# Graph attention and a mixture of experts on one core: 64-row score calls, spread blank records, and second matrices loaded in pieces

**Profiler page.** How to read it: one execution, slowest core, us unless ns; L and a number is a source line. 1 busy time by engine, 2 the same in 40 slices (tenths; PEclk the granted TensorE clock), 3 DMA queues, 4 the chain that set the end, 5 groups by cost and what they waited for, 6 DMA issues and landing times.

```text
span 5098.1 us, 107917 instructions
## 1 busy us (share of the span) xinstructions
PE 3544.9 (70%) x32051; PEld 2744.3 (54%) x32052; DVE 2943.9 (58%) x8874; ACT 1981.8 (39%) x6201; POOL 2432.3 (48%) x2696
## 2 busy tenths in 40 slices
PE   4553076777777767777777777777777777519992
PEld 1112055666666635666666654566666663519992
DVE  7776026777777742777777753577777774520001
ACT  0000054444444435444444444444444443204440
POOL 5787605555565511555666521455555550041113
PEclk9998588999999958999999976999999995659996
DMA  1000034555556614555555732455555571414553
GB/s 27 1 1 7 15 120 135 154 159 160 158 158 155 140 52 135 160 156 156 159 161 160 154 86 98 140 158 161 155 158 156 156 154 51 160 62 172 186 180 113
DMA packets 257843, 640.71 MB, mean 126 GB/s; under 512 B 58288, under 2 KB 121277, under 8 KB 250366
## 3 DMA queue, kind: packets, MB, share of 16 engines
q0 software_dynamic: 161280, 480.04, 34.7%
q1 hardware_dynamic: 96510, 160.07, 9.3%
HBM read 588.91 MB, written 51.00 MB: 126 GB/s over the span
## 4 chain that ended last, share of the span: by engine, by line
PE 37%; DMA 21%; issue 17%; POOL 4%; DVE 4%; another core or an unknown queue 1%; ACT 1%; POOLq 1%; DVEq 1%; SPq 0%; ACTq 0%
DMA arena<-kv_d,gidx 19%; PE bank L1246 7%; PE bank L1236 5%; PE bank L1223 4%; PE bank L1356 4%; PE bank L1368 4%; PE bank L1286 3%; PE bank L1213 3%; POOL arena L495 2%; PE bank L1287 2%; PE bank L1229 1%; PE bank L1208 1%; POOL tok_d L535 1%; DVE arena L755 1%
## 5 line engine op out<-in xcount | busy, mean ns | idle before, releaser
L495 POOL DMA_INDIRECT arena<-kv_d,gidx x1776 | 1714.6, 965 | 1207.2 <-PE bank L1246 696.1
L1236 PEld LDWEIGHTS bank<-qbd,kt_s 128*128 128x128 f32 x7104 | 978.6, 199 | 56.9 <-ACT kt_s L999 21.0
L1236 PE MATMUL bank<-qbd,kt_s 128*128 128x128 f32 x7104 | 975.4, 282 | 27.3 <-ACT kt_s L999 19.3
L1223 PE MATMUL bank<-ident,arena 128*128 128x128 f32 x3552 | 697.0, 291 | 417.3 <-DMA arena<-kv_d,gidx 376.2
L711 DVE TENSOR_REDUCE sc<-bank 128x32 f32<-128x512 f32 x888 | 613.8, 692 | 620.9 <-remote 279.5
L1246 PE MATMUL bank<-att,arena 128*64 128x64 f32 x14208 | 652.5, 232 | 274.8 <-DVE arena L755 209.3
L1246 PEld LDWEIGHTS bank<-att,arena 128*64 128x64 f32 x14208 | 532.2, 141 | 448.9 <-issue 420.6
L999 ACT ACTIVATE kt_s<-bank 128x512 f32<-128x512 f32 x888 | 521.8, 588 | 592.0 <-PE bank L1223 545.4
L1223 PEld LDWEIGHTS bank<-ident,arena 128*128 128x128 f32 x3552 | 416.7, 145 | 586.9 <-DMA arena<-kv_d,gidx 547.7
L736 DVE TENSOR_TENSOR att<-at_s,arena 128x256 f32<-128x256 f32 x1776 | 638.0, 421 | 83.3 <-DVE at_s L732 66.7
L473 POOL DMA_INDIRECT rec_d<-arena x391 | 451.3, 1154 | 173.7 <-issue 126.9
(11 more groups left out here) (207 smaller groups left out, 3659.4 us busy)
## 6 DMA issues: line engine op xcount, KB each, us to landing
arena<-in_pack SPq DMA_DIRECT2D x56, 1030.0 KB, 5.0
arena<-kv_d,gidx POOLq DMA_INDIRECT x1776
xin<-hid_d SPq DMA_DIRECT2D x175, 128.0 KB
kv_d<-arena SPq DMA_DIRECT2D x75, 256.0 KB, 2.0
hid_d<-arena SPq DMA_DIRECT2D x100, 128.0 KB
y_d<-arena SPq DMA_DIRECT2D x56, 128.0 KB, 3.6
rec_d<-arena POOLq DMA_INDIRECT x391
xin<-in_x SPq DMA_DIRECT2D x25, 128.0 KB
```

The source lines that it names most:

```text
L495: pool.indirect_dma_start(kv[:, t // UB, t % UB, :], None, kv_d, bass.IndirectOffsetOnAxis(gidx[:, h, t - h * HT:t - h * HT + 1], 0),).the ...
L1223: ins = pe.transpose(bank[4 + p % 2][:, o:o + P], kv[:, t // UB, t % UB, c * P:(c + 1) * P], ident[:, :])
L1236: ins = mm(bk[:, o:o + P], kt_s[:, p % 2, u, c, :], qbd[:, p % 4, u, :], start=False, stop=(c == KC - 1), skip_group_check=True)
```

**Starting point.**

| what | before |
|---|---|
| median of three runs | 5099.48 us |
| profiled execution: its own time / its span | 5100.07 us / 5098.1 us |
| mean granted TensorE clock | 0.892 |
| TensorE matmul busy | 3544.9 us (70%) |
| VectorE / ScalarE / GpSimd busy | 2943.9 (58%) / 1981.8 (39%) / 2432.3 us (48%) |
| score matmuls (L1236) | 7104, 975.4 us busy |
| score reductions (L711) | 888, 613.8 us busy |
| spread of the weights (L736) | 1776, 638.0 us busy |
| gathers (L495) | 1776; GpSimd idle before them 1207.2 us |
| gathered and other DMA | 640.71 MB, mean 126 GB/s |
| chain that ended last | PE 37%, DMA 21% (gathers 19%), issue 17% |

**Reference program.**

```python
Q = (h @ Wq.T + bq).reshape(-1, H, DH)
K = (h @ Wk.T + bk).reshape(-1, H, DH)
V = (h @ Wv.T + bv).reshape(-1, H, DH)
scores = jnp.einsum('ehd,egd->ehg', Q[src], K[tgt]) / jnp.sqrt(jnp.float32(DH))
attn = jax.nn.softmax(scores, axis=-1)
msg = jnp.einsum('ehg,egd->ehd', attn, V[tgt]).reshape(-1, HID)
msg = msg + Ee[et]
proj = msg @ Wo.T + bo
return jax.ops.segment_sum(proj, src, num_segments=n_nodes)
...
h = gelu(jnp.einsum('end,edh->enh', xe, W1) + b1[:, None, :])   # 8 experts, top 2 of them per node
y = jnp.einsum('enh,ehd->end', h, W2) + b2[:, None, :]
```

**Modification.** Four things are changed. Blank records come from a constant and point to rows spread over all nodes. The weights are spread by one VectorE instruction for four tiles, in a layout with the node ahead of the value head. The second matrices are loaded in four pieces between the feed-forward stage's steps, and their biases after two of the first expert loads. A score call over 128 rows and 128 columns becomes two over 64 rows and 64 columns: even value heads go to one bank, odd ones to another, each bank holding the four tiles of two pairs, so that both reductions of a group wait for its second pair.

```diff
-        att = sb("att", [P, 2, UB, H, W, H])
+        att = sb("att", [P, 2, UB, W, H, H])
...
-            sp.wait_ge(S.rec_blank, 2)
-            sp.dma_start(rec_d.rearrange("(p t) x -> p t x", p=P), rec[:, :, :]).then_inc(S.rec_filled, 16)
+            sp.dma_start(rec_d.rearrange("(p t) x -> p t x", p=P), A.c_blank).then_inc(S.rec_filled, 16)
...
-            sp.dma_start(w2r, A.w2).then_inc(S.w2_landed, 16)
...
-            with nc.sync.Fori(1, NG) as i:
+            for i in range(1, NG):
                 f_loads(i)
+                sp.dma_start(w2r[:, 2 * i - 2:2 * i], A.w2[:, 2 * i - 2:2 * i]).then_inc(S.w2_landed, 16)
                 f_stores(i - 1)
...
-            for p in range(MR):
-                w1_load(p)
-            sp.dma_start(b2r, A.b2).then_inc(S.w2_landed, 16)
+            w1_load(0)
+            w1_load(1)
+            sp.dma_start(b2r, A.b2).then_inc(S.wl_landed, 16)
+            w1_load(2)
+            w1_load(3)
...
                 def best(p, at):
-                    dve.wait_ge(S.score_done, at[p])
+                    r, q = p % 2, p // 2 % 2
+                    dve.wait_ge(S.score_done, at[p + 1 - r])
                     dve.tensor_reduce(
-                        sc[:, p // 2 % 2, 2 * (p % 2):2 * (p % 2) + 2], bank[p % 4][:, :].rearrange("p (t g s h) -> p t h g s", t=2, g=H, s=W),
+                        sc[:, q].rearrange("p t (c r) h -> p (t c) r h", r=2)[:, :, r, :],
+                        bank[2 * q + r][:, :].rearrange("p (x s h) -> p x h s", x=2 * UB, s=W),
                         AX.X, ALU.max).then_inc(S.score_read, 1)
...
-                    for u in range(UB):
-                        ins = dve.tensor_tensor(
-                            att[:, q, u],
-                            at_s[:, q, u].unsqueeze(2).to_broadcast([P, H, W, H]),
-                            onehot[:, ds((i * TURN + j) * UB + u, 1), :].squeeze(1).unsqueeze(1).unsqueeze(3).to_broadcast([P, H, W, H]),
-                            ALU.mult)
-                        if u % 2:
-                            ins.then_inc(S.att_ready, 1)
+                    dve.tensor_tensor(
+                        att[:, q].rearrange("p t s g h -> p t s (g h)"),
+                        at_s[:, q].rearrange("p t g h -> p t (g h)").unsqueeze(2).to_broadcast([P, UB, W, H * H]),
+                        onehot[:, ds((i * TURN + j) * UB, UB), :].unsqueeze(3).to_broadcast([P, UB, W, H * H]),
+                        ALU.mult).then_inc(S.att_ready, 2)
...
-                    bk = bank[p % 4]
-                    pe.wait_ge(S.score_read, at[p])
-                    mm(bk[:, :], ohT[:, ds(i * 2 + p // 4, 1), :].squeeze(1),
-                       maskc[:, 2 * (p % 4):2 * (p % 4) + 2, :].rearrange("p t n -> p (t n)"),
-                       start=True, stop=False, skip_group_check=True)
+                    pair = [bank[p // 2 % 2 * 2 + r] for r in range(2)]
+                    if p % 2 == 0:
+                        pe.wait_ge(S.score_read, at[p + 1])
+                        for r in range(2):
+                            mm(pair[r][:, :], ohT[:, ds(i * 2 + p // 4, 1), :].squeeze(1),
+                               maskc[:, 4 * (p // 2 % 2):4 * (p // 2 % 2) + 4, 0:P],
+                               start=True, stop=False, skip_group_check=True)
                     pe.wait_ge(S.kT_ready, at[p])
                     for u in range(2):
                         for c in range(KC):
-                            o = u * D + c * P
-                            ins = mm(bk[:, o:o + P], kt_s[:, p % 2, u, c, :], qbd[:, p % 4, u, :],
-                                     start=False, stop=(c == KC - 1), skip_group_check=True)
+                            for r in range(2):
+                                o, rr = (2 * (p % 2) + u) * P + c * DH, r * DH
+                                ins = mm(pair[r][:, o:o + DH], kt_s[rr:rr + DH, p % 2, u, c, :], qbd[rr:rr + DH, p % 4, u, rr:rr + DH],
+                                         start=False, stop=True, skip_group_check=True)
                     ins.then_inc(S.score_done, 1)
...
-                                     att[:, b % 2, u, g].rearrange("p s h -> p (s h)"),
+                                     att[:, b % 2, u, :, g, :],
...
-            pe.wait_ge(S.w2_landed, 32)
+            pe.wait_ge(S.w2_landed, (NG - 1) * 16)
...
+        "c_blank": np.stack([(r[:, None] + P * np.arange(ET)) % N, np.full((P, ET), W)], -1).astype(np.int32),
```

More of the change, by code:

```diff
@@ L247, in build @@
                  "hist_done hist_copied wincnt_done base_ready ohwin_ready rank_ready rank_read "
-                 "slot_ready rec_blank rec_filled wid_ready wid_stored wid_landed rec_landed onehot_ready "
+                 "slot_ready rec_filled wid_ready wid_stored wid_landed rec_landed onehot_ready "
                  "ranks_all scattered oht_done oht_copied cnt_done cnt_copied chain_s chain_r "
@@ L450, in _ @@
         def _(pool):
-            pool.memset(rec[:, :, 0:1], 0).then_inc(S.rec_blank, 1)
-            pool.memset(rec[:, :, 1:2], W).then_inc(S.rec_blank, 1)
             for s, k in ((S.hist_used, 2), (S.x0_ready, G), (S.hT_done, G), (S.q_ready, G), (S.kvp_ready, 2),
@@ L716, in largest @@
                     dve.wait_ge(S.score_read, at[2 * j + 5])
-                    dve.tensor_reduce(mx[:, j % 2], sc[:, j % 2], AX.X, ALU.max).then_inc(S.chain_m, 1)
+                    dve.tensor_reduce(mx[:, j % 2], sc[:, j % 2].rearrange("p t g h -> p t h g"), AX.X, ALU.max).then_inc(S.chain_m, 1)
                 def shifted(j, at):
@@ L721, in shifted @@
                     dve.wait_ge(S.chain_m, at[2 * j])
-                    dve.tensor_tensor(sx[:, q], sc[:, q], mx[:, q].unsqueeze(3).to_broadcast([P, UB, H, H]),
+                    dve.tensor_tensor(sx[:, q], sc[:, q], mx[:, q].unsqueeze(2).to_broadcast([P, UB, H, H]),
                                       ALU.subtract).then_inc(S.exp_in, 1)
@@ L727, in weights @@
                     dve.wait_ge(S.exp_out, bt[j])
-                    dve.reduce_sum(sm[:, q], ex[:, q], AX.X).then_inc(S.chain_z, 1)
+                    dve.reduce_sum(sm[:, q], ex[:, q].rearrange("p t g h -> p t h g"), AX.X).then_inc(S.chain_z, 1)
                     dve.wait_ge(S.chain_z, at[2 * j])
@@ L731, in weights @@
                     dve.wait_ge(S.chain_m, at[2 * j + 1])
-                    dve.tensor_tensor(at_s[:, q].rearrange("p t g h -> p t h g"), ex[:, q], rc[:, q].unsqueeze(3).to_broadcast([P, UB, H, H]),
+                    dve.tensor_tensor(at_s[:, q], ex[:, q], rc[:, q].unsqueeze(2).to_broadcast([P, UB, H, H]),
                                       ALU.mult).then_inc(S.chain_z, 1)
                     dve.wait_ge(S.chain_z, at[2 * j + 1])
-                    for u in range(UB):
-                        ins = dve.tensor_tensor(
-                            att[:, q, u],
-                            at_s[:, q, u].unsqueeze(2).to_broadcast([P, H, W, H]),
-                            onehot[:, ds((i * TURN + j) * UB + u, 1), :].squeeze(1).unsqueeze(1).unsqueeze(3).to_broadcast([P, H, W, H]),
-                            ALU.mult)
-                        if u % 2:
-                            ins.then_inc(S.att_ready, 1)
+                    dve.tensor_tensor(
[3 more added lines that the diff above has]
+                        ALU.mult).then_inc(S.att_ready, 2)
                 def windows(i):
@@ L926, in _ @@
             dve.wait_ge(S.eid_landed, 16)
-            dve.wait_ge(S.w2_landed, 32)
+            dve.wait_ge(S.wl_landed, 16 * (L * NWL + len(late) + 1))
             with nc.vector.Fori(0, MT // MR) as i:
```

**Effect.** Run time went up by 29.1%.

The changed kernel takes 6581.03 us (median of eight runs, 6575.32 to 6585.02) against 5099.28 us for the kernel before: a ratio of 1.2909, 95% interval [1.2895, 1.2924]. The forecast was 4950 us. The profiled execution's span is 6581.4 us at a mean granted TensorE clock of 0.592, against 0.892 before.

The account below looks back on a forecast made before the run. It took an edge-phase chain of waits through aggregates, gathers and key transposes as the bound, with TensorE busy three quarters; 75, 35, 30 and 10 us, 150 off 5099, gave 4950 us, between 4830 and 5070.

Parts of the forecast that it names:

- The sum: Whole kernel: score calls 75 us, blank records 35, second matrices 30, mixture biases 10, together 150 us off 5099.
- The score calls' own gain: Edge phase: overlapping 64-row calls save about 0.34 us a pair, 300 us over 888 pairs, a quarter counted: 75 us.
- close behind: Edge phase: gather loop, two VectorE score reductions and GpSimd's issues nearly bound too, so only a quarter of 300 us counted.
- The case for slower: Edge phase: 64-row calls do not overlap, sixteen passes take 2.16 us, kernel about 5335 us; chance of slower 0.14.
- The other three parts: Outside the score calls: blank records, single spread instruction and second matrices in pieces, with earlier mixture biases, give 75 us.
- Blank records spread over rows: Mostly at a layer's end: gathering different rows saves about 9 us a layer, 35 us in all.
- one spreading instruction: VectorE's weight spreading: eases VectorE, which is not the bound; no gain of its own was priced.
- second matrices in pieces: Feed-forward stage: 8.4 MB no longer stand whole before its first loads, about 30 us saved.
- the wait before the experts: Mixture: it no longer waits for four weight loads before its biases, 10 us saved.

**Why the prediction was wrong.**

**The main cause.** The changed kernel is 1482 us slower mainly because TensorE's clock, granted at 0.97 to 1.00 of full in most of the edge phase before, falls to its lower level, 0.50, near the start of each edge phase and stays there to the layer's end. In the changed kernel's own trace a pair's work, from start to start, is at the high level 1.04 us of scores, 0.58 of transposes, 0.62 of aggregates and 0.26 of mask, 2.50 us in all, and at the low level 1.91, 1.04, 1.05 and 0.48, 4.48 us. A whole group of two pairs, with its waits, took 7.03 us just before the clock fell and 10.11 us after. That is 3.08 us a group, an estimate of about 1370 us over 444 groups, most of the 1482. TensorE's waits for gathers, 376 us before and 21 us after, vanish behind it. The intervention that bears this out added work. In the changed kernel TensorE stands still once in every group, because an aggregate waits for VectorE; four useless 512-column products put in there brought the clock to 0.88 and the time from 6581 to 5645 us.

**What took the clock down** is the score part in two steps that had to meet: the reductions that wait for the second pair, and the score calls split in two. The late reductions alone, put into the kernel before, left the clock at 0.93 (5380 us, where the kernel before took 5146 beside it). The split calls alone, with VectorE's additions moved ahead of its reductions so that TensorE no longer stood still in every group, left it at 0.79 with 64-row calls (5387 us) and at 0.97 with 128-row calls (5294 us). Wait and split calls together gave 0.50, at either height (6581 and 7842 us). "TensorE: Matmul & The Clock Gate" in the Trainium skill, section "What's actually happening", says that the throttled state is the default and activity releases it; the run with the useless products agrees (0.88 against 0.50). But a busy share does not tell which: TensorE was busy 358 of 400 us at 0.50, and 311 of 400 at 0.99 before. Why the two together hold the low level, and why the clock was lower with half-height calls, no run here settles.

**The sum took TensorE's speed as given.** The prediction priced the new calls with durations read at a clock of 0.97 to 1.00 and counted 75 us of gain from them. This is the step that failed; the runs showed the clock at 0.50 and a group of two pairs at 10.11 us in place of 7.03: a change in what TensorE does, and in when it stands still, can change the price of everything on it.

**The score calls' own gain was mis-sized too.** The forecast was a saving of 0.34 us a pair, because aggregates of the same moved size overlap. The calls do overlap: sixteen passes take 1.97 us with 64 rows and 3.52 us with 128 rows at the low clock, 1.11 and 1.89 at the high one. But at the high clock 1.11 us is no less than the eight passes of 128 columns before, 1.05 us. Each 64-row pass still loads 128 columns of keys, and there are twice as many loads, which fill 0.97 of the 1.11 us; the aggregates, used as the model, load 64 columns. In 1000 to 1400 us, at the low clock, a load of the 64-row calls comes to 112 ns of busy time (141.4 us for 1266), one of the 128-row calls to 223 ns (220.5 for 987). "TensorEngine Tiling (Array Packing)" in the Trainium skill, section "Key Properties", says that different tiles can load and multiply in parallel; the factor of two agrees. "TensorE: Matmul & The Clock Gate" in the Trainium skill, section "LDWEIGHTS (loading the stationary operand)", says that a load's time goes by columns and not by rows; the mean length of one load agrees, 325 ns with 64 rows and 332 ns with 128.

**The late reductions were named as "close behind" and given no price.** Put alone into the kernel before, they cost 234 us (5380 against 5146 us). An aggregate waits for VectorE's reading of its bank, and that addition stands in VectorE's order behind a reduction that now waits one pair longer; TensorE's idle time before aggregates rose from 275 to 945 us over that run.

**The case for slower had another mechanism.** The prediction gave 5335 us for 64-row calls that do not overlap. Split calls over 128 rows, which cannot overlap, took 5294 us with the wait removed, but that is not the kernel that was measured: its calls overlapped, and it took 6581 us.

**The other three parts were right in their sum.** Blank records spread over rows, one spreading instruction and second matrices in pieces were to give 75 us; with the score part alone put back, the kernel was 64 us faster than the one before (ratio 0.9879, 0.986 to 0.9897). The three were not timed apart. In the traces the wait for the first loads of the feed-forward stage fell from 40.4 to 20.8 us (30 us were forecast) and the wait before the experts from 89.7 to 82.0 us (10 us). The DMA share near a layer's end, 0.74 before, was 0.55, as the spread blank records were meant to bring about; about 37 of the 64 us are then left for them and the spreading instruction, an estimate by difference.

**What to carry to other kernels.**

When a change alters what the matmul engine does between two waits, read the granted clock of that stage first, and ask whether the engine could end at its lower level; a price read at the high level holds only while the clock does. Before cutting a call in two, count its weight loads: a split that halves the moved columns and the rows but leaves the loaded columns doubles the loads. A reduction made to wait later also delays whatever stands behind it in its engine's order, so put the work that frees another engine's buffers ahead of it; here that order alone was worth 1194 us (6581 against 5387 us, the clock at 0.79 in place of 0.50).

**What the runs showed of the hardware.**

- The granted clock can stay at its lower level for a whole stage of about 1400 us in which the matmul engine shows 89% busy, and useless matmuls can pay: 1776 of them more, 936 us less.
- With the same calls, a wait elsewhere decided the level: sixteen 128-row passes a pair ran at 0.50 with one stop of 1.25 us a group and at 0.97 without it, 7842 against 5294 us, one run each.
- With half-height calls the clock was lower than with full-height ones, whose other half multiplied zeros: 0.79 against 0.97, one run each.
- Gathers of whole blank tiles, which all read one row, keep the DMA engines busier at the same rate: a share of 0.74 at 154 GB/s against 0.55 at 156 GB/s with spread rows.
